# Another order of the same operations in a fused attention and feed-forward kernel

## The chip, the core and the metric

One core of a Trainium2 chip runs the whole kernel. The metric is the device time of one execution in microseconds. Of the core's engines, TensorE (PE) multiplies matrices into PSUM, ScalarE (ACT) applies functions and copies, VectorE (DVE) and GpSimd (POOL) work elementwise, and SyncE (SP) issues the DMAs. Each engine runs its own list of instructions in order; semaphores hold an instruction back until another engine's result is there.

## The reference

For eight sequences of 512 tokens of width 256, one layer of attention, then a network, each with its input added and a layer norm behind it:

```python
h = layernorm(x) * ln_scale + ln_bias
c_q, c_kv = h @ w_down_q.T, h @ w_down_kv.T          # 128 wide
q, k, v = c_q @ w_up_q.T, c_kv @ w_up_k.T, c_kv @ w_up_v.T   # 16 heads of 64
q, k = rope(q), rope(k)
out = softmax(q @ k.T / 8) @ v
x = layernorm(x + (out @ w_out.T + x))
h = silu(x @ w1.T * s1) * (x @ w2.T * s2)
h = gelu(gelu(h @ h1.T * sh1) @ h2.T * sh2)
x = layernorm(x + h @ w3.T * s3)
```

(The reference also picks the 64 highest scores of a row, but no result uses them.)

## The kernel before

Attention runs first for all eight sequences, then the network. The attention function lists, for each engine, one body for a sequence: the first sequence is written out, the next six run in a loop, and the last is written out. A body goes through the 16 heads. What the change touches lies within these bodies.

**A head.** The scores of head h+1 are made while head h is finished. On TensorE, `scores(b, h, pair)` fills two of the four banks of ps_s with four matmuls (L530); in the text S0 and S1 are the two pairs. `transposes(b, h, kt)` turns the exps of one key tile into ps_t by four transposes (L543, called T0 to T3), which has two buffers. `values(b, h, kt)` multiplies the turned exps with v into ps_v (L556 and L557, called V0 to V3), in two parts, since numbers are kept as a rounded part (hi) and its rest (lo). On VectorE, `maxes` (L737) takes a score pair's row maxima; on ScalarE `exps` (L625) makes the exps of the pair from it. ScalarE's `pt_his` (L634) copies a turned tile, rounded, into pt_hi, VectorE's `pt_los` (L743) writes the rest into pt_lo. ScalarE's `copy_pv` (L641, L642) copies the finished ps_v to ua and ub, and GpSimd's `add_parts` (L887) adds these for a pair of heads.

**What waits for what.** T0 of a head waits for that head's four exps. T of key tile kt waits for pt_lo of tile kt-2, V of a tile for its pt_lo, pt_hi of tile kt for V of tile kt-2. Scores wait for the exps of the head before, whose banks they take.

**Side work.** Between these steps, at numbered places, an engine does work for the same, the last or the next sequence. The units, by the names in the tables: `hT` (the normed input turned), `c` (down projections), `qk` (a group of q or k projected, L499), `v` (L490), `rb` (one over the row sums, turned by L506 and multiplied into `at`, L779), `out` (a quarter of the output projection for a half of the heads, L512; added into xr at L785 and L788). All of them use the one bank ps_m: TensorE waits for the eviction of the unit before (`done`) ahead of each. ScalarE evicts qk (L672) and the rounded part of c and v, VectorE the rest. Others are on one engine only: `hi` (L654, the rounded part of a rotated q or k, with `rope_los` on GpSimd, L350, behind it), `rinv` (L750 with a copy at L752), `ln` (a layer norm in six pieces of four steps, all at L180; norm 1 is of the next sequence's xn, norm 2 of the last one's xr) and `look` (two steps at L856, which gather the low bits of the network's weights).

GpSimd runs its own list: it multiplies and combines q or k with the rope table (L333 to L340), writes hl, and adds ua and ub. SyncE's list moves each finished group of q or k, in 16 DMAs each (`moves`, L373 and L376), into the layout that the scores read, loads the next input and weights, and stores x1.

**What sets the order.** Three tables, PE_PLACES, ACT_PLACES and DVE_PLACES, name for each head and place the units to be done there; the loops over heads fix where the places lie between the steps:

```python
place(h, 0); next_scores(h, 0); place(h, 1); transposes(b, h, 0)
place(h, 2); transposes(b, h, 1); place(h, 3); next_scores(h, 1)
...
```

Of the kernel before, what the change touches and what calls it, by code (L numbers as in the profile page):

```python
# [61 lines left out]
def nth(b, key):  # L62
# [24 lines left out]
]  # L87
ACT_PLACES = [
# [16 lines left out]
]  # L105
DVE_PLACES = [
# [12 lines left out]
    {0: [('rinv', 5)], 3: [('rb', 5)], 6: [('look', 2)]},  # L119
    {0: [('out', 0, 0)], 3: [('v', 2, 0)], 6: [('out', 0, 1), ('rinv', 6)]},  # L120
    {3: [('rb', 6)], 6: [('out', 0, 2)]},
    {3: [('v', 3, 0)], 6: [('rinv', 7), ('out', 0, 3)]},
# [89 lines left out]
def attention(nc, x, w_dn, w_upq, w_upk, w_upv, w_o, ln_sb, rope, x1_dram, ident, ident_built, wf, low_bits,  # L212
              w_f32, wf_loaded):
    with ExitStack() as ctx:
# [38 lines left out]
        rinv = sb("rinv", [P, H, TT])  # L253
# [103 lines left out]
        def _(sp):  # L357
# [63 lines left out]
            def body(b, first=False, last=False):  # L421
                if not first and not last:

                    sp.wait_ge(chunk_seen, LOOKS * b + 1)
                    load_xn(b + 1)
                moves(b, 1, 1)
                moves(b, 0, 2)
                moves(b, 1, 2)
                moves(b, 0, 3)
                load_look(b, 0, last)  # L430
                moves(b, 1, 3)
                if not first:
                    store_x1(b - 1)
                load_look(b, 1, last)
                if not last:
                    moves(b + 1, 0, 0)
                load_look(b, 2, last)
                if not first:

                    sp.wait_ge(x1_stored, 16 * b)  # L440
                    load_xr(b)
                if not last:
                    moves(b + 1, 1, 0)
                if not last:
                    moves(b + 1, 0, 1)
# [16 lines left out]
        def _(pe):  # L462
# [112 lines left out]
            def body(b, first=False, last=False):  # L575
# [13 lines left out]
                for h in range(H):  # L589
                    place(h, 0)  # L590
                    next_scores(h, 0)
                    place(h, 1)
                    transposes(b, h, 0)
                    place(h, 2)
                    transposes(b, h, 1)
                    place(h, 3)
                    next_scores(h, 1)
                    place(h, 4)
                    transposes(b, h, 2)
                    place(h, 5)  # L600
                    values(b, h, 0)
                    place(h, 6)
                    values(b, h, 1)
                    place(h, 7)
                    transposes(b, h, 3)
                    place(h, 8)
                    values(b, h, 2)
                    place(h, 9)
                    values(b, h, 3)
                    place(h, 10)  # L610
# [9 lines left out]
        def _(act):  # L620
# [66 lines left out]
            def body(b, first=False, last=False):  # L687
# [19 lines left out]
                for h in range(H):  # L707
                    place(h, 0)
                    copy_prev(h)
                    place(h, 1)  # L710
                    pt_his(b, h, 0)
# [8 lines left out]
                    place(h, 6)  # L720
# [12 lines left out]
        def _(dve):  # L733
# [88 lines left out]
            def body(b, first=False, last=False):  # L822
# [37 lines left out]
                for h in range(H):  # L860
                    place(h, 0)
                    next_maxes(h, 0)
                    pt_los(b, h, 0)
# [19 lines left out]
        def _(pool):  # L883
# [13 lines left out]
            def body(b, first=False, last=False):  # L897
# [5 lines left out]
                combine(pool, nc.gpsimd, b, 0, 2)  # L903
                add_parts(b, 0)
                rope_los(pool, nc.gpsimd, b, 0, 2)
# [7 lines left out]
                combine(pool, nc.gpsimd, b, 0, 3)  # L913
                rope_los(pool, nc.gpsimd, b, 0, 3)
                add_parts(b, 2)
# [11 lines left out]
                add_parts(b, 4)  # L927
                if not last:
                    rope_los(pool, nc.gpsimd, b + 1, 0, 0)
                if not last:  # L930
                    multiply(pool, nc.gpsimd, b + 1, 1, 0, 0)
# [4 lines left out]
                add_parts(b, 5)  # L936
                if not last:
                    rope_los(pool, nc.gpsimd, b + 1, 1, 0)
                if not last:
                    multiply(pool, nc.gpsimd, b + 1, 0, 0, 1)  # L940
# [4 lines left out]
                add_parts(b, 6)  # L945
                if not last:
                    rope_los(pool, nc.gpsimd, b + 1, 0, 1)
                if not last:
                    multiply(pool, nc.gpsimd, b + 1, 1, 0, 1)
# [375 lines left out]
```

## Time and profile before

| what | value |
|---|---|
| median of 3 runs | 1915.22 us (1912.87 to 1925.66) |
| the profiled execution | 1918.88 us, its span 1917.1 us |
| PE busy | 1761.8 us (92%) |
| DVE busy | 1218.3 us (64%) |
| ACT busy | 1241.8 us (65%) |
| POOL busy | 699.3 us (36%) |

The span is the time from the first instruction to the last. An engine's busy time is the union of its instructions. Matmuls overlap in the records, so that a busy PE need not be at its peak. The shares are over the whole span, in which attention and the network have different limits; the stretches by sequence in the rows below separate them.

### The profile page before, as it was taken

What the parts mean: (1) busy time and instruction counts of PE and PEld (TensorE: products, weight loads), DVE (VectorE), ACT (ScalarE), POOL (GpSimd) and SP (SyncE); (2) the same over time, 40 slices, a digit from 0 to 9 for tenths busy, and PEclk for the clock granted to TensorE, in tenths of its full rate; (3) what the DMA queues carried; (4) which work ended last, traced back from release to release, by engine and by line L of the source; (5) the groups of instructions that cost most, each with busy time, mean ns of one, the idle gap of its engine ahead of it and who ended that gap; (6) DMA issues with size and microseconds to landing.
All of it is one profiled execution on the core that took longest, in us unless ns stands there. A gap on an engine that the chain in (4) does not pass through costs nothing. (4 is left out here: it accounts for less than half of the span.)

```text
span 1917.1 us, 28835 instructions
## 1 busy us (share of the span) xinstructions
PE 1761.8 (92%) x8513; PEld 1390.9 (73%) x8513; DVE 1218.3 (64%) x2090; ACT 1241.8 (65%) x2499; POOL 699.3 (36%) x498
## 2 busy tenths in 40 slices
PE   3589999989989999999999988599999999999997
PEld 1367877777767777767777766488888888888886
DVE  4478889799799789799788786423341423334242
ACT  1379888879889788889788886334343443434352
POOL 0266666666667666666666640000000000000000
PEclk7699999999999999999999999699999999999999
DMA  3344535535445436445444455200000000000000
GB/s 126 80 96 109 122 87 130 122 86 130 113 99 136 102 89 151 97 97 134 100 107 125 93 135 205 89 1 0 23 10 13 22 0 22 0 22 0 22 11 12
DMA packets 71171, 149.40 MB, mean 78 GB/s; under 512 B 18448, under 2 KB 32016, under 8 KB 70416
## 3 DMA queue, kind: packets, MB, share of 16 engines
q1 hardware_dynamic: 71056, 148.20, 30.4%
q8 instruction: 31, 0.51, 0.1%
q14 instruction: 84, 0.69, 0.1%
HBM read 39.08 MB, written 8.39 MB: 25 GB/s over the span
## 5 line engine op out<-in xcount | busy, mean ns | idle before, releaser
L743 DVE TENSOR_TENSOR pt_lo<-ps_t,pt_hi 128x512 fp32r<-128x512 f32 x512 | 337.7, 685 | 55.1 <-ACT pt_hi L634 52.8
L625 ACT ACTIVATE ex<-ps_s,negmax 128x512 f32<-128x512 f32 x512 | 348.9, 696 | 31.8 <-DVE negmax L737 31.1
L737 DVE TENSOR_REDUCE negmax<-ps_s 128x2 f32<-128x1024 f32 x256 | 311.5, 1217 | 76.6 <-PE ps_s L530 63.1
L634 ACT ACTIVATE pt_hi<-ps_t 128x512 fp32r<-128x512 f32 x512 | 293.4, 600 | 57.7 <-PE ps_t L543 45.3
L543 PE MATMUL ps_t<-ident,ex 128*128 128x128 f32 x2048 | 294.4, 274 | 15.9 <-DVE pt_lo L743 15.4
L543 PEld LDWEIGHTS ps_t<-ident,ex 128*128 128x128 f32 x2048 | 246.8, 141 | 74.6 <-DVE pt_lo L743 27.9
L530 PE MATMUL ps_s<-k_st,q_st 128*128 128x512 f32 x1024 | 294.7, 410 | 4.0 <-DMA k_st<-hl 4.0
L556 PE MATMUL ps_v<-pt_hi,v_st 128*128 128x512 f32 x512 | 237.7, 464 | 41.3 <-DVE pt_lo L743 39.0
L1205 ACT ACTIVATE whole<-bank,sc 128x512 f32<-128x512 f32 x128 | 88.1, 688 | 263.7 <-PE bank L1088 263.7
L1088 PE MATMUL bank<-act_a,w_r 128*128 128x512 f32 x1024 | 241.2, 396 | 0.0
L1088 PE MATMUL bank<-act_b,w_r 128*128 128x512 f32 x1024 | 241.2, 396 | 0.0
L1088 PEld LDWEIGHTS bank<-act_a,w_r 128*128 128x128 f32 x1024 | 192.9, 188 | 47.1
L1088 PEld LDWEIGHTS bank<-act_b,w_r 128*128 128x128 f32 x1024 | 192.9, 188 | 47.1
L350 POOL TENSOR_TENSOR hl<-rm,hl 128x1024 fp32r<-128x1024 f32 x61 | 145.4, 2384 | 203.5 <-ACT hl L654 203.5
L530 PEld LDWEIGHTS ps_s<-k_st,q_st 128*128 128x128 f32 x1024 | 187.7, 192 | 40.3 <-issue 4.7
L333 POOL TENSOR_TENSOR rm<-rq,cs 128x512 f32<-128x512 f32 x122 | 161.3, 1322 | 150.2 <-DVE hl L350 73.8
L1234 DVE TENSOR_TENSOR act_a<-whole,act_a 128x512 fp32r<-128x512 f32 x128 | 88.1, 688 | 196.4 <-ACT act_a L1184 195.6
L557 PE MATMUL ps_v<-pt_lo,v_st 128*128 128x512 f32 x512 | 202.5, 395 | 0.0
L556 PEld LDWEIGHTS ps_v<-pt_hi,v_st 128*128 128x128 f32 x512 | 96.6, 189 | 96.0 <-DVE pt_lo L743 85.0
L334 POOL TENSOR_TENSOR rm<-rq,cs 128x512 f32<-128x512 f32 x122 | 162.3, 1330 | 0.0
L1234 DVE TENSOR_TENSOR act_b<-whole,act_b 128x512 fp32r<-128x512 f32 x64 | 43.7, 692 | 149.1 <-ACT act_b L1184 149.1
L512 PE MATMUL ps_m<-wo,at 128*128 128x256 f32 x512 | 128.2, 395 | 4.6 <-DVE at L779 3.1
(104 smaller groups left out, 2471.8 us busy)
## 6 DMA issues: line engine op xcount, KB each, us to landing
k_st<-hl SPq DMA_DIRECT2D x512, 128.0 KB, 2.4
q_st<-hl SPq DMA_DIRECT2D x512, 64.0 KB, 2.0
xn<-wf SPq DMA_DIRECT2D x16, 512.0 KB, 4.0
w_f<-wf SPq DMA_DIRECT2D x2, 4096.0 KB, 15.5
xn<-x SPq DMA_DIRECT2D x8, 512.0 KB, 4.0
xr<-x SPq DMA_DIRECT2D x8, 512.0 KB, 4.2
x_dram<-xr SPq DMA_DIRECT2D x8, 512.0 KB, 2.9
xf<-x_dram SPq DMA_DIRECT2D x8, 512.0 KB, 3.3
```

The costliest lines, as they stand in the source:

```text
L333: ops.tensor_tensor(rm[:, 2 * e, :], rq[:, e, :], (cos, sin)[e], ALU.mult)
L334: ops.tensor_tensor(rm[:, 2 * e + 1, :], rq[:, e, :], (sin, cos)[e], ALU.mult).then_inc(rope_mul, 1)
L350: ops.tensor_tensor(hl[:, :, 1, :], rm[:, 0:2, :], hl[:, :, 0, :].bitcast(F32), ALU.subtract).then_inc(rope_lo, 1)
L530: ins = nc.tensor.matmul(ps_s[:, t, :], q_st[:, slot, t * P:(t + 1) * P], k_st[:, slot, part, :], start=part == 0, stop=part == 1)
L543: ins = nc.tensor.transpose(ps_t[:, kt % 2, t * P:(t + 1) * P], ex[:, h % 2, t, kt * P:(kt + 1) * P], ident[:])
L556: nc.tensor.matmul(ps_v[:], v_st[:, kt, h, :], pt_hi[:, kt % 2, :], start=kt == 0, stop=False)
L557: nc.tensor.matmul(ps_v[:], v_st[:, kt, h, :], pt_lo[:, kt % 2, :], start=False, stop=kt == TT - 1).then_inc(pv_done, 1)
L625: nc.scalar.activation(ex[:, h % 2, t, :], ps_s[:, t, :], ACT.Exp, bias=negmax[:, h % 2, t:t + 1], accum_out=rsum[:, h, t:t + 1]).then_inc ...
L634: nc.scalar.activation(pt_hi[:, kt % 2, :], ps_t[:, kt % 2, :], ACT.Copy).then_inc(pt_hi_done, 1)
L737: nc.vector.tensor_reduce(negmax[:, h % 2, 2 * pair:2 * pair + 2], ps_s[:, 2 * pair:2 * pair + 2, :], AX.X, ALU.max, negate=True).then_inc ...
L743: nc.vector.tensor_tensor(pt_lo[:, kt % 2, :], ps_t[:, kt % 2, :], pt_hi[:, kt % 2, :].bitcast(F32), ALU.subtract).then_inc(pt_lo_done, 1)
L1088: ins = nc.tensor.matmul(dst, w, xp, start=k + part == 0, stop=k + part == k_tiles)
```

## The change

The same operations are listed in another order on all engines. In the fixed part of a head, TensorE does T0 first, then S0 and T1, where it did S0, T0 and T1; and T3 goes ahead of V1 instead of behind it. ScalarE does pt_hi of tile 0 ahead of the copies of ps_v, not behind them. VectorE does pt_lo of tile 0 ahead of the first max. The tables put the side work elsewhere. GpSimd does `rope_los` ahead of `add_parts` at four places, and behind it at one. SyncE stores x1 of the last sequence and loads xr ahead of k's last group.

```diff
 PE_PLACES = [
-    {4: [('rb', 7)], 6: [('qk', 0, 0, 2)], 8: [('out', 1, 0)]},
...
+    {3: [('qk', 0, 0, 2)], 6: [('rb', 7)], 8: [('out', 1, 0)], 9: [('qk', 0, 1, 2)]},
...
@@ block.sync, body
-                load_look(b, 0, last)
-                moves(b, 1, 3)
                 if not first:
                     store_x1(b - 1)
+                load_look(b, 0, last)
+                if not first:
+
+                    sp.wait_ge(x1_stored, 16 * b)
+                    load_xr(b)
+                moves(b, 1, 3)
                 load_look(b, 1, last)
...
@@ block.tensor, body
                 for h in range(H):
-                    place(h, 0)
+                    transposes(b, h, 0)
+                    place(h, 1)
                     next_scores(h, 0)
-                    place(h, 1)
-                    transposes(b, h, 0)
                     place(h, 2)
                     transposes(b, h, 1)
...
                     place(h, 6)
+                    transposes(b, h, 3)
                     values(b, h, 1)
-                    place(h, 7)
-                    transposes(b, h, 3)
                     place(h, 8)
@@ block.scalar, body
                     place(h, 0)
+                    pt_his(b, h, 0)
+                    place(h, 1)
                     copy_prev(h)
-                    place(h, 1)
-                    pt_his(b, h, 0)
                     place(h, 2)
...
@@ block.vector, body
                     place(h, 0)
+                    pt_los(b, h, 0)
+                    place(h, 1)
                     next_maxes(h, 0)
-                    pt_los(b, h, 0)
                     place(h, 2)
@@ block.gpsimd, body
                 combine(pool, nc.gpsimd, b, 0, 2)
+                rope_los(pool, nc.gpsimd, b, 0, 2)
                 add_parts(b, 0)
-                rope_los(pool, nc.gpsimd, b, 0, 2)
```

On TensorE, at the beginning of a head (head 2 of the first sequence, with nothing at its places so far), the order before has the next scores, then two transposes:

```order
L530 MATMUL ps_s<-k_st,q_st 128x512 x4
L543 MATMUL ps_t<-ident,ex 128x128 x8
L530 MATMUL ps_s<-k_st,q_st 128x512 x4
L543 MATMUL ps_t<-ident,ex 128x128 x4
L556 MATMUL ps_v<-pt_hi,v_st 128x512
L557 MATMUL ps_v<-pt_lo,v_st 128x512
```

Now the same stretch begins with T0, and T3 stands ahead of the second value product:

```order
L543 MATMUL ps_t<-ident,ex 128x128 x4
L530 MATMUL ps_s<-k_st,q_st 128x512 x4
L543 MATMUL ps_t<-ident,ex 128x128 x4
L530 MATMUL ps_s<-k_st,q_st 128x512 x4
L543 MATMUL ps_t<-ident,ex 128x128 x4
L556 MATMUL ps_v<-pt_hi,v_st 128x512
L557 MATMUL ps_v<-pt_lo,v_st 128x512
L543 MATMUL ps_t<-ident,ex 128x128 x4
```

T0 moved ahead of the scores, and T3 ahead of V1.

On VectorE, in head 2 of the first sequence, the norm of the next input (ln_ names) stands before between the head's own pt_lo, behind its second max:

```order
L737 TENSOR_REDUCE negmax<-ps_s 128x2
L779 TENSOR_TENSOR at<-ps_m,ua 128x512
L743 TENSOR_TENSOR pt_lo<-ps_t,pt_hi 128x512
L180 TENSOR_TENSOR ln_t<-ln_t,ln_vh 128x4
L180 SCALAR_TENSOR_TENSOR ln_y<-ln_t,ln_y 128x4
L180 TENSOR_TENSOR ln_t<-ln_y 128x4
L180 TENSOR_TENSOR ln_t<-ln_t,ln_vh 128x4
L743 TENSOR_TENSOR pt_lo<-ps_t,pt_hi 128x512
```

Now these steps stand behind head 1's last pt_lo, and only the scaling of xn is inside head 2 (line numbers are 3 lower):

```order
L740 TENSOR_TENSOR pt_lo<-ps_t,pt_hi 128x512 x2
L747 RECIPROCAL rinv<-rsum 128x8
L749 COPY rinv_b<-rinv 128x512
L180 TENSOR_TENSOR ln_t<-ln_t,ln_vh 128x4
L180 SCALAR_TENSOR_TENSOR ln_y<-ln_t,ln_y 128x4
L180 TENSOR_TENSOR ln_t<-ln_y 128x4
L180 TENSOR_TENSOR ln_t<-ln_t,ln_vh 128x4
L180 SCALAR_TENSOR_TENSOR ln_y<-ln_t,ln_y 128x4
L180 TENSOR_TENSOR ln_t<-ln_y 128x4
L180 TENSOR_TENSOR ln_t<-ln_t,ln_vh 128x4
L180 SCALAR_TENSOR_TENSOR ln_y<-ln_t,ln_y 128x4
L740 TENSOR_TENSOR pt_lo<-ps_t,pt_hi 128x512
```

Two norm pieces moved from head 2 and the start of head 3 to the border of heads 1 and 2.

On SyncE, in the loop's body, k's last group (k_st), x1's store (x_dram), a weight load for a look (xn<-wf) and the load of xr change places:

```order
+L407 REGISTER_ALU
+L408 ISA
+L408 DMA x_dram<-xr 128x1024
 L413 ISA
 L418 ISA
 L418 DMA xn<-wf 128x1024
+L435 REGISTER_ALU
+L383 ISA
+L383 DMA xr<-x 128x4x256
 L363 REGISTER_ALU
 L376 DMA k_st<-hl 32x1024 x16
```

The store and the load of xr moved ahead of k's sixteen DMAs.

## Rows read from the trace of the kernel before

**Rows 1.** Stretches of the span: sequences two, seven and eight, and the network.
```profile
core 0: us, PE busy (x) PEld busy (x) DVE busy (x) ACT busy (x) POOL busy (x), PEclk, DMA share, GB/s
222.70:361.90 139.20, 131.17 (x698) 103.70 (x697) 121.04 (x198) 117.82 (x258) 91.21 (x64) 1.00 0.47 113
...
919.40:1060.10 140.70, 133.12 (x697) 104.96 (x696) 120.33 (x198) 118.10 (x258) 91.12 (x64) 0.99 0.46 111
1060.10:1188.60 128.50, 117.76 (x638) 93.52 (x637) 102.22 (x163) 106.77 (x233) 52.53 (x37) 1.00 0.46 125
1188.60:1917.10 728.50, 694.39 (x2983) 556.95 (x2981) 249.77 (x525) 295.33 (x436) 1.26 (x1) 0.97 0.06 22
```

**Rows 2.** Who waited for whom from 501.4 to 640.5: us, times, longest.
```profile
PEld ps_v L556 <- DVE pt_lo L743: 8.5, 18, 2.2
```

**Rows 3.** TensorE in order of time, heads 2 and 3 (start, us, instruction).
```profile
519.73 1.09 PE L530 MATMUL ps_s<-k_st,q_st 128*128 128x512 f32 x4
...
531.01 1.09 PE L530 MATMUL ps_s<-k_st,q_st 128*128 128x512 f32 x4
...
534.44 0.60 PE L543 MATMUL ps_t<-ident,ex 128*128 128x128 f32 x4
534.79 0.48 PE L556 MATMUL ps_v<-pt_hi,v_st 128*128 128x512 f32 x1
...
536.24 1.89 PE L512 MATMUL ps_m<-wo,at 128*128 128x256 f32 x8
539.92 0.50 PE L556 MATMUL ps_v<-pt_hi,v_st 128*128 128x512 f32 x1 [1.79 <-DVE pt_lo L743]
```

**Rows 4.** Groups of VectorE from 501.4 to 640.5: busy us, mean ns, idle before.
```profile
L743 DVE TENSOR_TENSOR pt_lo<-ps_t,pt_hi 128x512 fp32r<-128x512 f32 x64 | 42.2, 685 | 5.1 <-ACT pt_hi L634 4.9
L737 DVE TENSOR_REDUCE negmax<-ps_s 128x2 f32<-128x1024 f32 x32 | 38.9, 1217 | 7.7 <-PE ps_s L530 5.3 <-issue 2.3
...
L180 DVE SCALAR_TENSOR_TENSOR ln_y<-ln_t,ln_y 128x4 f32<-128x4 f32 x6 | 3.0, 508 | 0.1
...
L180 DVE TENSOR_SCALAR xr<-xr,ln_mv,ln_y 128x256 f32<-128x256 f32 x4 | 1.4, 409 | 0.0
```

**Rows 5.** VectorE in order of time, norm steps in heads 2 and 3.
```profile
527.47 1.20 DVE L180 SCALAR_TENSOR_TENSOR ln_y<-ln_t,ln_y 128x4 f32<-128x4 f32 x1
...
534.48 3.66 DVE L180 TENSOR_SCALAR xn<-xn,ln_mv,ln_y 128x256 f32<-128x256 f32 x4
```

**Rows 6.** GpSimd in order of time, beside these steps.
```profile
527.37 1.28 POOL L334 TENSOR_TENSOR rm<-rq,cs 128x512 f32<-128x512 f32 x1
...
535.11 1.29 POOL L339 TENSOR_TENSOR rm<-rm 128x512 f32<-128x512 f32 x1
```

**Rows 7.** Looks, ln_y steps and rinv copies of the whole span: ns min/median/max.
```profile
L856 DVE TENSOR_TENSOR low_bits<-low_bits,xn x48: 425/1274/1753, 165.4 to 1165.9; 128x512 int32<-128x512 int32 x40, 128x256 int32<-128x256 int32 x8
...
L180 DVE SCALAR_TENSOR_TENSOR ln_y<-ln_t,ln_y x48: 152/163/1237, 7.5 to 1211.8; 128x4 f32<-128x4 f32 x48
...
L752 DVE COPY rinv_b<-rinv x64: 426/428/1162, 92.9 to 1187.8; 128x512 f32<-128x512 f32 x64
```

**Rows 8.** All engines in order of time, the beginning of head 4.
```profile
540.65 1.06 ACT L654 ACTIVATE hl<-rm 128x1024 fp32r<-128x1024 f32 x1
...
541.45 1.17 PE L530 MATMUL ps_s<-k_st,q_st 128*128 128x512 f32 x4
...
542.46 1.03 PE L543 MATMUL ps_t<-ident,ex 128*128 128x128 f32 x8
...
543.10 1.09 ACT L634 ACTIVATE pt_hi<-ps_t 128x512 fp32r<-128x512 f32 x2 [0.16 <-PE ps_t L543]
...
543.80 1.28 DVE L743 TENSOR_TENSOR pt_lo<-ps_t,pt_hi 128x512 fp32r<-128x512 f32 x2
544.07 0.69 ACT L625 ACTIVATE ex<-ps_s,negmax 128x512 f32<-128x512 f32 x1
```

**Rows 9.** SyncE's issues in order of time, k's move of group 3.
```profile
578.70 10.04 SPq L376 DMA_DIRECT2D k_st<-hl  x16
```

More of the change, by code:

```diff
@@ L70 @@
 PE_PLACES = [
[16 rows of a table removed]
+    {3: [('qk', 0, 0, 2)], 6: [('rb', 7)], 8: [('out', 1, 0)], 9: [('qk', 0, 1, 2)]},
+    {2: [('v', 0, 1)], 6: [('qk', 1, 0, 2)], 9: [('qk', 1, 1, 2)]},
+    {5: [('out', 1, 1)], 8: [('out', 1, 2)]},
[6 rows of a table added]
+    {8: [('out', 0, 0)]},
[3 rows of a table added]
+    {6: [('out', 0, 2)], 8: [('out', 0, 3)]},
+    {2: [('v', 2, 0)], 5: [('qk', 1, 0, 1)], 8: [('rb', 6)], 9: [('qk', 1, 1, 1)]},
+    {8: [('v', 3, 0)]},
 ]
 ACT_PLACES = [
[16 rows of a table removed]
[7 rows of a table added]
+    {},
[5 rows of a table added]
+    {},
+    {0: [('hi', 0, 1)], 2: [('v', 2, 0)], 4: [('qk', 1, 0, 1)], 7: [('qk', 1, 1, 1)]},
+    {7: [('v', 3, 0)]},
 ]
 DVE_PLACES = [
[12 rows of a table removed]
[L119 to L122, printed above, removed]
[9 rows of a table added]
+    {0: [('rinv', 4)], 6: [('out', 0, 0), ('look', 0)]},
+    {4: [('rb', 4)]},
+    {3: [('rinv', 5)], 6: [('out', 0, 1)]},
+    {0: [('look', 1)], 4: [('rb', 5)], 6: [('v', 1, 0)]},
+    {4: [('out', 0, 2)], 6: [('rinv', 6)]},
+    {0: [('out', 0, 3), ('look', 2)], 2: [('v', 2, 0)], 5: [('rb', 6)]},
+    {6: [('rinv', 7), ('v', 3, 0)]},
 ]
@@ L437, in body @@
                 load_look(b, 2, last)
-                if not first:
-                    sp.wait_ge(x1_stored, 16 * b)
-                    load_xr(b)
                 if not last:
@@ L719, in body @@
                     pt_his(b, h, 3)
-                    place(h, 6)
                     next_exps(h, 1)
@@ L913, in body @@
                 combine(pool, nc.gpsimd, b, 0, 3)
+                add_parts(b, 2)
                 rope_los(pool, nc.gpsimd, b, 0, 3)
-                add_parts(b, 2)
                 multiply(pool, nc.gpsimd, b, 1, 0, 3)
@@ L926, in body @@
                     combine(pool, nc.gpsimd, b + 1, 0, 0)
-                add_parts(b, 4)
                 if not last:
                     rope_los(pool, nc.gpsimd, b + 1, 0, 0)
+                add_parts(b, 4)
                 if not last:
@@ L935, in body @@
                     combine(pool, nc.gpsimd, b + 1, 1, 0)
-                add_parts(b, 5)
                 if not last:
                     rope_los(pool, nc.gpsimd, b + 1, 1, 0)
+                add_parts(b, 5)
                 if not last:
@@ L944, in body @@
                     combine(pool, nc.gpsimd, b + 1, 0, 1)
-                add_parts(b, 6)
                 if not last:
                     rope_los(pool, nc.gpsimd, b + 1, 0, 1)
+                add_parts(b, 6)
                 if not last:
```

73 rows, old and new, of tables (ACT_PLACES, DVE_PLACES, PE_PLACES) are left out of this document.

## Prediction

> **What bounds the kernel now.** I read the stretches by sequence first [rows 1], where each row has its length, then busy time and count of PE, PEld, DVE, ACT and POOL. From the second to the seventh sequence attention takes 222.7 to 1060.1, six times 139.6 us (the first and the last of the six are shown). The eighth takes 128.5 and the network behind it 728.5, which the change does not touch. In the second sequence VectorE is busy 121.0 us and ScalarE 117.8 of 139.2. TensorE's 131.2 overstate it, as its matmuls overlap: by the distance of their starts it is about 124.5, worked out below. So three engines are 85 to 89% full and none of them bounds the stage by its sum; what bounds it are heads in which one engine's work is bunched, and the hand-offs inside a head. Next the waits: TensorE stands mostly for VectorE, in one sequence 18 times for pt_lo ahead of a value product, 8.5 us in sum [rows 2]. The longest is in head 3, where the products stood 1.79 us [rows 3]; by the starts of their scores head 2 takes 11.3 us (519.73 to 531.01) and head 3 10.4 (to 541.45) [rows 3, 8]. What VectorE did meanwhile was norm work: four scalings of xn took 3.66 us in one piece [rows 5], while those of xr, with GpSimd between operations, take 0.41 each [rows 4]. At 527.47 a step on four columns took 1.20 us; it began 0.10 us behind a GpSimd multiply of 1.28, and another GpSimd operation stood beside the scalings [rows 5, 6]. Its median is 0.16 [rows 7]. The stretch that GpSimd gives VectorE is by sequence: xn 3.7 less 1.4, ln_y 3.0 less 6 x 0.16, a like sum for ln_t, and six looks whose median of 1.27 stands against a least of 0.43 [rows 4, 5, 7]: some 10 us of the 121, and in lumps.
>
> **Prices.** TensorE [rows 3]: a matmul of 512 columns starts 0.23 behind the one before ((1.09 - 0.40) / 3), so a score pair is 0.92, a value pair 0.46, a qk or v 0.7; four transposes take 0.35, and the first product behind them is 0.09 longer (0.48 for 0.39), 0.44 together, as for rb or hT; out is 1.7 (8 x (1.89 - 0.39) / 7), and c, with as many columns, 1.7. A head without side work is 8 x 0.23 + 4 x 0.44 + 8 x 0.23 = 5.4; sixteen of them, and a sequence's 16 qk, 8 v, 8 out, 8 rb, 2 hT and 2 c, are the 124.5. ScalarE [rows 8]: pt_hi 0.60 alone, 0.49 in a pair (0.55 taken), an exp 0.67, each copy of ps_v 0.6 by the shape of pt_hi: 6.1 a head; qk, v or c 0.6 likewise, hi 1.06. VectorE [rows 4]: 4 x 0.64 + 2 x 1.22 = 5.0 a head; at, v, c or hT 0.7 to 0.8 by the shape of pt_lo, out 0.4 by half its width, rinv 0.65 with its copy of 0.43 [rows 7], a norm piece 0.4 to 0.8 (of 256 columns 1.4), a look's two steps 1.4.
>
> **The change by loads.** No operation comes or goes; side work goes to other heads and places. I add up each engine's load by head from the tables and take the largest of the three as the head's time, since a head hands everything over to the next. Before, with the stretches as measured, heads 0 to 15 give 8.3, 8.2, 10.0, 10.6, 7.8, 8.4, 11.1, 9.2, 7.9, 7.1, 8.4, 8.7, 9.7, 7.8, 8.9, 7.8: together 139.9, where the trace has 139.6. Heads 3, 6, 7, 11 and 12 are VectorE's. By the new tables the norm pieces stand mostly at a head's end or start, two outs share a head (2, 13), and the heads give 8.9, 8.5, 8.9, 7.6, 9.0, 7.4, 9.6, 7.1, 9.0, 7.5, 7.8, 8.4, 7.8, 8.9, 9.0, 6.7: together 132.1, without stretch. That is the floor.
>
> **The change by hand-offs.** T0 now waits for the last exp of its own head with nothing in front of it, where it had the next scores before. From the start of T0 to pt_hi is 0.64 us, to pt_lo 1.34 [rows 8]; with the exp's end 0.13 ahead, ScalarE stands 0.8 us at each border between heads unless a unit lies there. Thirteen of the sixteen borders have one (a copy of 0.6, a hi of 1.06, or both), so 3 x 0.8 + 9 x 0.2 = 4.2 us a sequence are new idle time of ScalarE, most of it in heads where another engine is longer. At the same border VectorE has 2 us (the last pt_lo ends 1.3 behind its pt_hi, the next one begins 3.3 behind it), and that is where norm pieces and looks now stand. With these prices I followed all sixteen heads, wait by wait as the code has them, counting from a head's first pt_hi.
>
> Head 2 loses nothing: T0 -0.64, scores to 0.66, T1 to 1.04, scores to 1.96, T2 to 2.34, out to 4.05, V0 to 4.5; pt_lo 0 ends at 1.34, the xn scaling at 2.74, the max at 3.96, pt_lo 1 at 4.6; T3 to 5.1, V1 to 5.55, out to 7.3; the out sum at 5.0 lets the second max end at 6.2; pt_lo 2 and 3 end at 6.9 and 7.5, V2 and V3 at 7.8 and 8.2, and the next pt_hi stands at 8.8. That is TensorE's load, 8.9.
>
> Head 8 loses: qk runs from 1.0 to 1.7, but hi and the copies of ps_v are ahead of its copy, which ends at 3.36; only then may v start, as both use ps_m, and v's copy ends at 4.9, so the exps begin at 4.9 and not at 2.8; v's subtract ends at 5.7, the max at 6.9, rb's multiply at 7.6, and only then the next qk starts, at 7.7; V3 ends at 9.4. The head takes 10.1 against a load of 9.0.
>
> All heads so: 9.5, 8.1, 8.8, 8.2, 9.0, 8.7, 8.8, 7.6, 10.1, 7.4, 8.3, 7.6, 8.3, 8.6, 8.9, 7.5, together 135.4, 3.3 over the loads. I take 135.4, as it has the waits in it; the floor of 132.1 and the sum before bound it, and the slower rival below goes beyond. On the DMA queue x1 is stored and xr loaded ahead of k's move of group 3 instead of behind it: that move waits for GpSimd's hl, which my walk has at 74 us of the sequence; 10 us of issue follow [rows 9], and head 11's scores want it at 95. That costs nothing as long as it starts before 82.
>
> **The sum.** 139.6 - 135.4 = 4.2, for six sequences 25. The first, whose start waits for the first moves, and the last, which lacks the next one's projections, I take at 2 each: 29. The profiled execution took 1918.9 us (span 1917.1 and 1.8 around it), so 1889.9; the median of the runs shown is 3.7 lower, which makes 1886.
>
> **A rule on the same rows.** A GpSimd multiply of 1.28 us made a step of 0.16 last 1.20, while pt_lo, with one input in PSUM, stays at 0.685 in the mean of 64 [rows 4 to 6]. The Trainium skill, page "SBUF — State Buffer", section "Who interferes with whom", says that VectorE's second port pair is shared with GpSimd and locked for a whole instruction, and that whichever issues first makes the other stand; the trace agrees. By that rule a moved look that starts under a GpSimd operation would still pay that operation's whole rest.
>
> **The rivals.**
> *Loads alone decide* (chance 0.22): a wait inside a head is taken up by its neighbours, 132.1 a sequence. Six times 7.5, and 5 at each end, are 55: 1860. For it: before, the sum of the largest loads came within 1 us of the trace, though that order has waits too. Against: head 8's chain over one bank.
> *The stretch stays* (0.23): pieces and looks meet GpSimd at their new places as well. In my walk GpSimd is between operations for the pieces of heads 1, 2, 5 and 7, but two looks end within 1 us of its next start, and four of the eight rinv copies fall under its multiplies. If half of the 10 us comes back in heads that VectorE then leads, 135.4 becomes 139 to 140 and nothing is gained: 1905 to 1918. Border units that come late from TensorE would end here too: T0 and ScalarE then stand 0.8 us at each border, on ScalarE's 117.8 at most 131.
> *One bank for all side work* (0.13, slower): every rb, qk, v, out, c and hT goes through ps_m, and eight heads (0, 1, 4, 6, 8, 10, 12, 14) now have two or three of them close together with an eviction between. Head 8 paid 1.1 over its load. If the other seven pay as much, 7.7 on 135.4 make 143.1, 3.5 over before: 21 for six and 5 for the ends, 1941. It decides from four such heads on, as 4 x 1.1 is the 4.2 gained. For it: the exps of head 8 start 2 us late by it. Against: in most of those heads a value product stands between.
>
> **How the numbers follow.** The forecast's case has 0.42; its own range, 1.5 us either way in a sequence, is 1875 to 1898. A measurement of this kernel can tell about 1% from no change, 1896 and 1934. Faster: 0.22 and nine tenths of 0.42, 0.60; same: the rest of that and 0.23, 0.27; slower: 0.13. The range that leaves out 2 in 10 goes from 1852, below the loads' case, to 1922, above the stretch's.
>
> **What would show it.** Right: six sequences of 134 to 137 us; xn scalings near 0.41 and ln_y near 0.16; TensorE's waits for pt_lo halved; heads 2 and 3 under 9 us; T0 standing for exps under 0.5 us a head; head 8 the longest. Wrong: looks and pieces as long as before, or TensorE standing for evictions of ps_m (rq, at, v_st, xr) by more than 4 us a sequence, or scores of head 11 waiting for k's move.

## The result, and the profile after

The changed kernel takes 1906.21 us in the median of 8 runs (1901.85 to 1908.79), the kernel before 1915.24 beside it: a ratio of 0.994, 95% interval 0.9918 to 0.9962. That is 9 us less, where 29 were forecast. The profiled execution of after took 1903.6 us (span 1901.7), 15.3 less than that of before; the one of before lies 3.7 above its median, this one 2.6 below.

Stretches of after, columns as in [rows 1]: sequences two to seven together, one of them, the last, and the network.

```profile
222.50:1044.30 821.80, 791.54 (x4177) 612.41 (x4176) 669.17 (x1177) 713.20 (x1550) 541.31 (x384) 1.00 0.48 115
...
496.10:633.20 137.10, 131.93 (x698) 102.02 (x696) 111.30 (x197) 118.91 (x261) 90.18 (x64) 1.00 0.48 114
...
1044.30:1176.50 132.20, 118.11 (x638) 91.56 (x636) 100.39 (x163) 106.86 (x236) 52.29 (x37) 1.00 0.42 115
1176.50:1901.70 725.20, 689.52 (x2983) 553.82 (x2981) 249.87 (x526) 294.67 (x436) 1.26 (x1) 0.98 0.06 23
```

The six take 821.8 for 837.4: 15.6 less and not 25, 137.0 each and not 135.4. The last takes 132.2 for 128.5 [rows 1]: 3.7 more and not 2 less. The first ends at 222.5 for 222.7. The network, which is the same code, took 725.2 for 728.5; in the runs below it took 724 to 731 whatever the order, so its 3.3 are no gain of the change.

Groups of VectorE from 496.1 to 633.2, against [rows 4]:

```profile
L740 DVE TENSOR_TENSOR pt_lo<-ps_t,pt_hi 128x512 fp32r<-128x512 f32 x64 | 43.0, 685 | 17.9 <-ACT pt_hi L632 14.7 <-issue 2.8
...
L180 DVE TENSOR_SCALAR xn<-xn,ln_mv,ln_y 128x256 f32<-128x256 f32 x4 | 1.4, 407 | 0.0
...
L180 DVE SCALAR_TENSOR_TENSOR ln_y<-ln_t,ln_y 128x4 f32<-128x4 f32 x6 | 1.0, 162 | 0.3
```

The looks of sequences two to seven, least, median and longest in ns, against [rows 7]:

```profile
L853 DVE TENSOR_TENSOR low_bits<-low_bits,xn x36: 424/684/693, 309.0 to 1029.3; 128x512 int32<-128x512 int32 x30, 128x256 int32<-128x256 int32 x6
```

The stretch that GpSimd gave VectorE is gone, as forecast: a scaling of xn takes 0.41 us, ln_y 0.16, a look 0.68 (at most 0.69), and VectorE is busy 111.3 us a sequence and not 120 to 121. What VectorE gained it now spends standing: 14.7 us a sequence for pt_hi (4.9 before). The waits of the same stretch:

```profile
PEld ps_v L556 <- DVE pt_lo L740: 5.7, 15, 0.7
...
DVE pt_lo L740 <- issue: 2.8, 1, 2.8
...
ACT hl L652 <- DMA k_st<-hl: 0.9, 1, 0.9
```

TensorE's standing for pt_lo fell from 8.5 to 5.7 [rows 2], less than by half. Two rows stand out, one wait each in a sequence: VectorE 2.8 us for nothing that the profile shows (2.3 ahead of a max in [rows 4]), and, new, ScalarE for a move from hl. The first is the border between two turns of the loop; all engines in order of time there (the next sequence begins at 633.41):

```profile
633.18 0.60 ACT L663 ACTIVATE v_st<-ps_m 128x512 fp32r<-128x512 f32 x1
...
633.41 0.60 PE L543 MATMUL ps_t<-ident,ex 128*128 128x128 f32 x4
...
633.88 0.69 DVE L769 TENSOR_TENSOR v_st<-ps_m,v_st 128x512 fp32r<-128x512 f32 x1 [0.53 <-ACT v_st L663]
...
635.55 0.60 ACT L632 ACTIVATE pt_hi<-ps_t 128x512 fp32r<-128x512 f32 x1 [1.77 <-PE ps_t L543]
...
637.45 0.69 DVE L740 TENSOR_TENSOR pt_lo<-ps_t,pt_hi 128x512 fp32r<-128x512 f32 x1 [2.88 <-issue]
...
638.20 0.66 PE L543 MATMUL ps_t<-ident,ex 128*128 128x128 f32 x4 [1.20 <-DVE pt_lo L740]
```

T0 ends at 634.0, yet ScalarE takes its result 1.5 us later (0.6 to 1.0 at the loop's other four jumps), and VectorE's pt_lo 0 follows pt_hi 0 by 1.3 us where it follows by nothing inside a sequence. From T0 to pt_lo 0 pass 4.0 us (3.8 to 4.3 at the five jumps); head 4 of before takes 1.3 from T0 to pt_lo [rows 8].

Each head by the distance of its first pt_hi to the next head's, in us (fourth sequence; the walk's numbers from the prediction; "written" is the run unrolled_after below, with the loop written out):

```
head        0    1    2    3    4    5    6    7    8    9   10   11   12   13   14   15
walk      9.5  8.1  8.8  8.2  9.0  8.7  8.8  7.6 10.1  7.4  8.3  7.6  8.3  8.6  8.9  7.5
after   11.09 8.23 8.99 8.42 8.85 8.11 9.02 7.34 10.15 8.09 7.33 7.85 7.96 8.91 8.76 8.52
written  9.55 8.21 9.00 8.42 9.03 8.30 8.74 7.34 10.15 9.07 7.33 7.92 7.92 8.91 8.78 7.01
```

Heads 1 to 14 of after are within 1 us of the walk each, and 0.4 below it in sum. Over a border with a jump, head 15 and the next sequence's head 0 take 18.9 to 19.4 us together, for the walk's 17.0; over the borders ahead of the second and of the last sequence, which no jump precedes, 16.6. (The 19.6 in some expectations is the two heads of one sequence.)

### The profile page after: what moved, and what is told of

Read it like the earlier page. It is cut to its first block and busy times, and to the rows that moved or that the text cites. A ratio compares the mean times of both kernels' runs of the same rounds, so it can differ in the third digit from the quotient of the medians.

```text
span 1901.7 us, 28823 instructions
## 1 busy us (share of the span) xinstructions
PE 1758.9 (92%) x8513; PEld 1371.6 (72%) x8513; DVE 1158.9 (61%) x2090; ACT 1247.0 (66%) x2499; POOL 692.2 (36%) x498
## 5 line engine op out<-in xcount | busy, mean ns | idle before, releaser
L740 DVE TENSOR_TENSOR pt_lo<-ps_t,pt_hi 128x512 fp32r<-128x512 f32 x512 | 343.9, 685 | 155.3 <-ACT pt_hi L632 141.0
L632 ACT ACTIVATE pt_hi<-ps_t 128x512 fp32r<-128x512 f32 x512 | 299.4, 599 | 97.7 <-PE ps_t L543 68.2
L543 PE MATMUL ps_t<-ident,ex 128*128 128x128 f32 x2048 | 311.7, 275 | 12.7 <-DVE pt_lo L740 12.6
L530 PE MATMUL ps_s<-k_st,q_st 128*128 128x512 f32 x1024 | 300.1, 415 | 4.0 <-DMA k_st<-hl 4.0
L556 PE MATMUL ps_v<-pt_hi,v_st 128*128 128x512 f32 x512 | 243.3, 475 | 24.3 <-DVE pt_lo L740 22.6
L333 POOL TENSOR_TENSOR rm<-rq,cs 128x512 f32<-128x512 f32 x122 | 158.2, 1297 | 113.2 <-DVE hl L350 76.1
L530 PEld LDWEIGHTS ps_s<-k_st,q_st 128*128 128x128 f32 x1024 | 177.8, 191 | 29.5 <-issue 4.7
L334 POOL TENSOR_TENSOR rm<-rq,cs 128x512 f32<-128x512 f32 x122 | 157.8, 1294 | 0.0
L885 POOL TENSOR_TENSOR ua<-ua,ub 128x512 f32<-128x512 f32 x64 | 82.1, 1283 | 139.3 <-ACT ub L640 139.3
```

What stands on the lines that cost most here:

```text
L333: ops.tensor_tensor(rm[:, 2 * e, :], rq[:, e, :], (cos, sin)[e], ALU.mult)
L334: ops.tensor_tensor(rm[:, 2 * e + 1, :], rq[:, e, :], (sin, cos)[e], ALU.mult).then_inc(rope_mul, 1)
L530: ins = nc.tensor.matmul(ps_s[:, t, :], q_st[:, slot, t * P:(t + 1) * P], k_st[:, slot, part, :], start=part == 0, stop=part == 1)
L543: ins = nc.tensor.transpose(ps_t[:, kt % 2, t * P:(t + 1) * P], ex[:, h % 2, t, kt * P:(kt + 1) * P], ident[:])
L556: nc.tensor.matmul(ps_v[:], v_st[:, kt, h, :], pt_hi[:, kt % 2, :], start=kt == 0, stop=False)
L632: nc.scalar.activation(pt_hi[:, kt % 2, :], ps_t[:, kt % 2, :], ACT.Copy).then_inc(pt_hi_done, 1)
```

## The experiments

Theory A: the stretch is gone and the walk holds inside a sequence; what it left out is the jump back of the loop. Against it stood: one bank for all side work (C, G); GpSimd's order, and the chain of hl and its moves (F, H, I); the norm work beside the critical path. "Looped sequences" are means over windows between last value products, from the third sequence on unless said. A ratio is that of a run's median to the median of the kernel before beside it, with its 95% interval; the ratio of after is 0.994.

**Norm places of after in the order of before** (the rest as before; the piece that scales xn stands one place later, behind pt_lo 0 and the max):

```
 DVE_PLACES of before, its 'ln' and 'look' keys at after's heads and places, e.g.
-    {0: [('rinv', 2), ('ln', 2, 2), ('hT', 1)], 3: [('rb', 2)], 6: [('ln', 2, 3)]},
+    {0: [('ln', 2, 2), ('ln', 2, 3), ('ln', 2, 4), ('rinv', 2), ('hT', 1)], 3: [('rb', 2)]},
```

> The order of before on all engines, but VectorE's norm pieces and looks stand in the heads and places of after. Theory A (VectorE's stretched norm work was what made heads 3, 6, 7, 11 and 12 long): VectorE's busy time of a looped sequence falls from 120 us to some 112, and the looped sequences from 139.5 to 136.5-138; ratio 0.988-0.995. Rival B (the gain comes from the other order of transposes, scores and side units, the stretch lies beside other work): VectorE's busy time falls or not, the looped sequences stay at 139-140.5; ratio 0.997-1.005.

Measured: 2003.4 us, ratio 1.0424 (1.0395 to 1.0452); looped sequences 153.8, VectorE busy 124 in the one from 531.7. Both missed. The scalings of xn met GpSimd at their new place again, TensorE stood for pt_lo behind them, and then went on at half clock:

```profile
556.52 3.67 DVE L180 TENSOR_SCALAR xn<-xn,ln_mv,ln_y 128x256 f32<-128x256 f32 x4
...
560.85 0.50 PE L556 MATMUL ps_v<-pt_hi,v_st 128*128 128x512 f32 x1 [2.95 <-DVE pt_lo L743]
...
562.57 3.42 PE L512 MATMUL ps_m<-wo,at 128*128 128x256 f32 x8 [0.56 <-DVE at L779]
```

The out of eight matmuls took 3.42 us for 1.89 [rows 3]; heads 2 and 6 took 16.5 and 15.3 us. So a place is good only with the order around it: the norm places alone lose 14 us a sequence, where VectorE's load alone would have them gain. Which other part of the new order (T0 and T3 moved ahead, the places of the side work, GpSimd's or SyncE's list) brings how much was not tried one by one; k's move of group 3 begins 77.3 us into its sequence before and after, so that the new place of x1's store and xr's load moved nothing there. The reverse (before's norm places in after's order) was not tried, as hT's transposes in head 3 stand there ahead of the last piece.

**One norm piece moved inside a head:**

```
-    {1: [('ln', 1, 5)], 3: [('out', 1, 1)]},
+    {3: [('out', 1, 1)], 5: [('ln', 1, 5)]},
```

> The order of after, with the piece of the first norm that scales xn moved inside head 2, from between pt_lo 0 and the max to behind pt_lo 2, where GpSimd is at work. Theory S (it is the stretch beside GpSimd that costs, not the four scalings): the four take 3.6 us and not 1.37, heads 2 and 3 together grow by 1 to 2.3, looped sequences 138-139.3; ratio 0.999-1.005. Rival (they lie beside other work at that place too): within 0.5 us of 137.0; ratio 0.993-0.996.

Measured: 1947.1 us, ratio 1.0144 (1.0119 to 1.0169); looped sequences 142.6, heads 2 and 3 together 22.96 for 17.41. Theory S, at over twice its price. VectorE, GpSimd and TensorE in order of time, then the granted clock (the column behind POOL's) by the microsecond:

```profile
542.23 4.46 DVE L180 TENSOR_SCALAR xn<-xn,ln_mv,ln_y 128x256 f32<-128x256 f32 x4
...
547.34 0.51 PE L556 MATMUL ps_v<-pt_hi,v_st 128*128 128x512 f32 x1 [3.66 <-DVE pt_lo L740]
...
549.41 2.05 PE L530 MATMUL ps_s<-k_st,q_st 128*128 128x512 f32 x4
```

```profile
547.00:548.00 1.00, 0.66 (x3) 0.51 (x4) 0.62 (x2) 0.00 (x0) 0.92 (x2) 0.99 0.44 105
548.00:549.00 1.00, 1.00 (x7) 1.00 (x6) 0.00 (x0) 0.06 (x1) 1.00 (x1) 0.50 0.39 92
...
550.00:551.00 1.00, 1.00 (x4) 0.81 (x3) 1.00 (x2) 0.48 (x1) 0.40 (x1) 0.50 0.34 80
...
552.00:553.00 1.00, 1.00 (x8) 0.86 (x7) 1.00 (x2) 0.80 (x2) 0.00 (x0) 1.00 0.28 66
```

Four scalings take 4.46 us for 1.37, 3.1 more; TensorE stands 3.66 and then runs at 1.2 GHz until 551, so that four score matmuls take 2.05 for 1.17. So the two heads pay 3.1 for the stretch and, by subtraction, 2.4 for what follows it.

**The v of head 8 in head 9:**

```
 PE   head 8 -5: [('v', 0, 0)]   head 9 +5: [('v', 0, 0)]
 ACT  head 8 -3: [('v', 0, 0)]   head 9 +5: [('v', 0, 0)]
 DVE  head 8 -3: [('v', 0, 0)]   head 9 +5: [('v', 0, 0)]
```

> The order of after, with the v of head 8 moved to head 9 behind T2 on all three engines. Rival G (one bank for all side work decides: qk, v and rb follow each other there in head 8): head 8 falls from 10.15 us to 8.7-9.2 and the looped sequences from 137.0 to 135.8-136.2; ratio 0.989-0.992. Theory F (heads 8 and 9 end when hl in head 10 may start, and that stands for k's move): head 8 falls as much, head 9 grows by 0.7-1.3, looped sequences 136.6-137.2; ratio 0.993-0.995.

Measured: 1918.9 us, ratio 1.0009 (0.9996 to 1.0021); looped sequences 139.8. Head 8 took 9.82 for 10.15, heads 9 and 10 9.34 and 9.06 for 8.09 and 7.33. Neither: the one bank gives 0.3 us in head 8 (rb's multiply then stands 0.81 for GpSimd's sum), and out in head 9 came later by v, so that the look behind it fell under GpSimd:

```profile
590.76 3.48 DVE L853 TENSOR_TENSOR low_bits<-low_bits,xn 128x512 int32<-128x512 int32 x2
```

Beside it GpSimd's subtraction of hl ran from 590.97 for 2.73 us. A look's two steps take 1.4 undisturbed, and head 10 grew by 1.7. This is the case that the prediction named with the Trainium skill, page "SBUF — State Buffer", section "Who interferes with whom": what stands second stands for the rest of the other's instruction. The run agrees: the subtraction, which began 0.21 behind the look's first step, took 2.73 for 2.39, and the look's second step ended 0.54 behind it.

**The loop written out, of after and of before:**

```
-            with eng.Fori(1, NB - 1) as b:
+            for b in range(1, NB - 1):
```

> The order of after, with the loop over the six middle sequences written out, so that no engine jumps back. Theory A: head 0 falls from 11.1 us to about 9.5, the looped sequences from 137.0 to 134.3-135.5, and T0 to pt_lo 0 from 4.0 us to 1.4 there; ratio 0.985-0.990. Rival C (one bank for all side work makes head 0 long): 136.5-137.2, ratio 0.993-0.996. If the longer program itself costs time (code has to be fetched), every sequence grows by like amounts, and heads 1 to 15 show it too.

> The order of before, with the loop over the six middle sequences written out. Theory A (the jump costs the new order more, as it stands on ScalarE and VectorE one behind the other between T0 and pt_lo 0, while before the scores, the copies of ps_v and the first max lie over it): the sequences go from 139.5 to 138.7-139.5 only; ratio 0.996-1.000. Rival E (the jump costs both orders alike, some 1.5 us a sequence): 137.5-138.3; ratio 0.990-0.995.

Measured: after 1897.5 us, ratio 0.9879 (0.9856 to 0.9901), the fastest of all; before 1914.9, ratio 0.9989 (0.9972 to 1.0005). Sequences two to seven of each:

```profile
221.00:1034.30 813.30, 789.68 (x4177) 613.03 (x4176) 677.80 (x1177) 712.78 (x1550) 540.62 (x384) 1.00 0.48 116
```

```profile
222.10:1059.30 837.20, 793.89 (x4178) 625.62 (x4177) 724.40 (x1178) 708.58 (x1548) 546.31 (x384) 0.99 0.47 113
```

Without jumps after takes 135.55 a sequence, where the walk has 135.4, and the old order 139.5 as with them. So the five jumps cost after 8.5 us in six sequences, 1.4 a sequence, and before nothing on the whole. The borders show them larger: from 19.0 to 16.6 us in after, from 17.6 to 18.0 down to 16.2 in before; other heads take the rest back. In after these are heads 5 and 9 above all, 8.7 each in the mean of the third to the seventh sequence for 8.1 (head 9 of the fourth is 9.07 for 8.09, as hl there stands 1.83 for k's move; the chain of hl is below). In before heads 2 and 3 take 22.9 to 23.8 together in three of the six sequences, with a granted clock of 0.93 to 0.94, and 21.5 to 22.2 in the others; with the loop one of six ran at 0.93. Head 9 took 8.6 in two, for 7.5. That the old order lost nothing by its jumps is thus a balance of two effects.

**Other instructions first behind the jump:** in head 0 of the looped sequences the scores, the copies of ps_v and the first max ahead of T0, pt_hi 0 and pt_lo 0.

```
+                    if h == 0 and not first and not last:
+                        next_maxes(h, 0)
                     pt_los(b, h, 0)
```

> The order of after, but in head 0 of the six looped sequences the next scores, the copies of ps_v and the first max stand ahead of T0, pt_hi 0 and pt_lo 0, as before. Theory A (the jump back of the loop stands twice in series between T0 and pt_lo 0, since pt_hi 0 and pt_lo 0 are the first instructions of their engines behind it): head 0 falls from 11.1 us to 9.5-10.3 and the looped sequences from 137.0 to 135.5-136.5; ratio 0.989-0.993. Rival C (head 0 is long for its four side units over one bank, the jump lies beside them): looped sequences at 137 or above; ratio 0.994 or more.

Measured: 1906.2 us, ratio 0.993 (0.9909 to 0.9951), looped sequences 137.4. Theory A missed: over the border heads 15 and 0 take 18.5 to 20.5, for 18.9 to 19.4. ScalarE's first copy stands 1.65 us behind the jump, VectorE's first max begins 2.8 behind v's subtract. The wait belongs to the jump and not to what stands behind it. Rival C, four side units over one bank in head 0, has its 137 here, but unrolled_after rules it out: with the same units head 0 takes 9.55 there.

**Two sequences in a turn:** two jumps back are left of five (the expectation counts turns).

```
-            with eng.Fori(1, NB - 1) as b:
-                body(b)
+            with eng.Fori(0, (NB - 2) // 2) as i:
+                body(2 * i + 1)
+                body(2 * i + 2)
```

> The order of after, with two sequences in a turn of the loop: three jumps and not six. Theory A (each jump costs 1.5 to 2.5 us): the sequences behind a jump at 137.0, the others at 135.0-135.5, in sum 5 to 7 us less; ratio 0.990-0.992. Rival (it is the writing out as such, not the jump): as unrolled_after in all, or as after in all.

Measured: 1908.5 us, ratio 0.9943 (0.9922 to 0.9964): no gain over after, against theory A. Sequences without a jump ahead take 135.9 and 136.1, with one 141.2:

```profile
357.40:493.30 135.90, 131.32 (x698) 102.14 (x696) 112.83 (x197) 118.65 (x261) 89.89 (x64) 1.00 0.49 116
493.30:634.50 141.20, 133.68 (x697) 103.36 (x696) 111.73 (x197) 118.80 (x259) 90.23 (x64) 0.99 0.47 112
```

```profile
496.50 1.11 PE L544 MATMUL ps_t<-ident,ex 128*128 128x128 f32 x4 [2.86 <-issue]
```

A jump over twice the code costs 5.1 us (141.2 less 136.1), as TensorE itself stands 2.86 there; its T0 and scores then take 1.11 and 2.06 us for 0.60 and 1.17. One of the two queues that bring instructions carries more: of after, then of this run (packets, MB, share):

```profile
q8 instruction: 31, 0.51, 0.1%
```

```profile
q8 instruction: 83, 1.36, 0.3%
```

Where they fall tells more. From 363 to 1040 us after has no packet on queue 8 and these on the other; this run has both:

```profile
q14 instruction: 52, 0.43, 0.2%
```

```profile
q8 instruction: 33, 0.54, 0.3%
q14 instruction: 51, 0.42, 0.2%
```

In after, 4 of the 52 come in the 6 us from 633 on, around one border. The packets as such do not cost: written out, queue 8 brings 60 packets in all, and that run is the fastest.

The Trainium skill, page "Runtime: NRT & Kernel Launch", section "Instruction fetch mechanics", says that code is fetched ahead in order only, and that a jump to what an engine no longer holds stands for a fetch. These rows agree: VectorE is idle 2.7 to 3.2 us at after's jumps and ScalarE 0.8 to 1.8; TensorE stands only with the long body, the one in which queue 8 goes on bringing packets. Which packet an engine stood for, no row names.

**What stands last ahead of the jump:** v of head 15 and rinv 7 earlier, and, as control, rinv 7 alone.

```
 v_early:    PE 15 {2: [('v', 3, 0)]}   ACT 15 {2: [('v', 3, 0)]}   DVE 15 {2: [('v', 3, 0)], 3: [('rinv', 7)]}
 rinv_early: DVE 15 {3: [('rinv', 7)], 6: [('v', 3, 0)]}
```

> The order of after, with the v of head 15 behind the first scores of that head (as head 14 has it) and rinv 7 behind pt_lo 1, so that pt_lo 3 is VectorE's last instruction ahead of the jump. Theory J (VectorE stands 2.8 us from its last instruction of a turn to its first of the next, whichever they are, and in after that last one is v's subtract, 1.2 us behind pt_lo 3): VectorE's first pt_lo of the next turn comes 1 to 1.7 us earlier by T0, heads 15 and 0 together fall from 19.6 to 18.0-18.7 us, the looped sequences behind a jump from 137.0 to 135.5-136.2; ratio 0.988-0.991. Rival K (ScalarE's pt_hi 0 behind its own jump decides, or the hl chain takes the gain back): looped sequences at 136.7 or above, ratio 0.993-0.996. A look or piece that falls under GpSimd would show as an operation stretched to over twice its least.

> The order of after, with rinv 7 alone moved ahead in head 15; v's subtract stays VectorE's last instruction. Theory J: VectorE's last instruction ends when it did, as it waits for v's copy, so nothing moves: heads 15 and 0 together 19.3-19.8, looped sequences 136.8-137.3; ratio 0.993-0.996. Rival L (any earlier instruction of VectorE at the border helps): 136.5 or less.

Measured: 1913.0 us, ratio 0.9972 (0.9957 to 0.9987), looped sequences 137.8; the control 1907.8, 0.9937 (0.9916 to 0.9959), 137.5. J is not shown. Head 0 falls to 9.41, and pt_lo 0 follows pt_hi 0 at once, at 640.12; but in the control, where v's subtract is still the last, head 0 falls to 9.48 and pt_lo 0 follows by 0.25 us. In both, pt_hi 0 itself came later: ScalarE stood 2.40 ahead of it in v_early, 1.0 of it behind T0's end, and 2.53 in the control (1.77 in after). And in both rinv's copy, now under GpSimd, was stretched: in v_early it took 1.39, TensorE stood 2.13 for pt_lo behind it and was granted 0.56 from 637 to 640, and head 15 took 10.24. The borders of v_early take 19.3 to 20.1, those of the control 19.1 to 19.9. What the jump would cost with VectorE's end earlier and no stretch stays open.

**hl's place on ScalarE:** of the next q, group 0, later in head 10; and of k, group 3, earlier, at the end of head 7, with and without the loop.

```
 hl_later    head 10  -    {0: [('hi', 0, 0)], 3: [('qk', 1, 0, 0)]},
                      +    {3: [('qk', 1, 0, 0)], 5: [('hi', 0, 0)]},
 hl_earlier  head 7   -    {},
                      +    {7: [('hi', 1, 3)]},
             head 8   -    2: [('hi', 1, 3), ('qk', 0, 0, 0)]
                      +    2: [('qk', 0, 0, 0)]
```

> The order of after, with ScalarE's hl of the next sequence's q, group 0, in head 10 behind pt_hi 2 and not ahead of pt_hi 0. Theory F (that hl overwrites what k's move of group 3 reads, so it stands for the landing of a move that now starts 5 us later; 0.9 us a sequence): heads 9 and 10 together fall by 0.5-1 us, the looped sequences from 137.0 to 136.0-136.5, no wait of hl for k_st; ratio 0.990-0.993. Rival H (GpSimd's chain behind hl is what is short of time: its multiplies, hl and the moves all come 4 us later): heads 11 to 15 take more, looped sequences 137.0-138.

> The order of after, with ScalarE's hl of k, group 3, at the end of head 7 and not behind the copies of ps_v in head 8. Theory I (head 8 is long because rb's multiply stands for GpSimd's sum, which stands behind hl's subtraction, and k's move, for which hl in head 10 stands, starts from it too): head 8 falls from 10.15 us to 8.8-9.4, heads 9 and 10 together by 0.4-0.8, head 7 grows by 0.3-0.7, looped sequences from 137.0 to 135.5-136.3; ratio 0.988-0.992. Rival G (one bank: qk, v and rb one behind the other): head 8 stays above 9.7, looped sequences 136.5-137.5. A look or norm piece that falls under GpSimd by the shift would show as an operation stretched to over twice its least, and could take back 1 to 2 us.

> hl_earlier with the loop written out. Theory A with I (the jump and the hl chain are costs apart): looped sequences at 133.0-134.5, median 1883-1892, ratio 0.982-0.987. Rival (one hides the other, as hl in head 10 stands for a move either way): 135 or more, ratio 0.987-0.990.

Measured: hl_later 1947.3 us, 1.015 (1.0126 to 1.0174), looped sequences 143.7; hl_earlier 1926.6, 1.0043 (1.0028 to 1.0058), 140.0; written out 1917.3, 1.0001 (0.9984 to 1.0018), 138.6. All three missed their ratios. In hl_later hl no longer stands for k's move and head 9 fell to 7.37, as theory F has it; what differs from before by 5 us is hl, which after has 4.8 us earlier in its sequence, and not the move. But head 10 took 14.3: the sum of ua and ub stands behind hl's subtraction on GpSimd, and VectorE's multiply stood 5.15 us for it, pt_lo 2 behind it. In hl_earlier head 8 took 9.6 or 11.2 in turn, and head 7 took 10.0 for 7.34: hl there stands 2.33 for the landing of q's move. Theory I missed the wait on that side. The chain in after, of the DMA queue, ScalarE and GpSimd in order of time:

```profile
557.76 10.01 SPq L373 DMA_DIRECT2D q_st<-hl  x16
...
569.81 1.06 ACT L652 ACTIVATE hl<-rm 128x1024 fp32r<-128x1024 f32 x1
570.95 2.39 POOL L350 TENSOR_TENSOR hl<-rm,hl 128x1024 fp32r<-128x1024 f32 x1 [5.37 <-ACT hl L652]
573.37 10.05 SPq L376 DMA_DIRECT2D k_st<-hl  x16
585.25 1.06 ACT L652 ACTIVATE hl<-rm 128x1024 fp32r<-128x1024 f32 x1 [0.86 <-DMA k_st<-hl]
```

One buffer hl goes through hl, its subtraction, 16 moves and their landing, 15.4 us from one to the next; eight a sequence would by this pair be 124 of its 137, an estimate. Where two follow at that distance, ScalarE stands.

**The last sequence in the order of before**, first without GpSimd's order, then with it:

```
+                if last:
                     for h in range(H):
                         place(h, 0)
                         next_scores(h, 0)
                         place(h, 1)
                         transposes(b, h, 0)
...
+                else:
```

> The order of after in the first seven sequences; the last one has the order and places of before on TensorE, ScalarE, VectorE and the DMA queue (GpSimd's stays). Theory A (without the next sequence's projections the new borders lie empty, and the order of before is the better one there): the last sequence takes 128-129 us instead of 132.2, the looped ones stay at 137.0; ratio 0.992. Rival D (the last sequence's loss comes from where the sequence ahead of it leaves the engines, or from the norm work): it stays at 131 or more; ratio 0.994.

> As last_as_before, and the last sequence has GpSimd's order of before too, so that the sum of ua and ub in head 2 no longer stands behind hl's subtraction. Theory A (the last sequence's loss lies in its own order, and the 14.15 us of head 2 came from GpSimd's order being mixed with the rest): head 2 at 10-10.5, the last sequence at 127.5-129; ratio 0.988-0.991. Rival D (the last sequence's loss is handed over by the sequence ahead): 131 or more.

Measured: 1903.3 us, 0.9904 (0.9881 to 0.9926), last sequence 132.0; then 1902.5, 0.9914 (0.9888 to 0.994), last sequence 130.7. Heads 4, 8 and 13 return to 7.05, 7.40 and 7.52 (8.84, 10.59 and 8.92 in after): the new order does lose there. In the first run head 2 took 14.15, as the multiply stood 2.74 for GpSimd's sum behind hl, and TensorE fell to half clock; with GpSimd's order 10.03, but head 3 took 11.4, as ScalarE stood 3.3 for q's move from hl. At 130.7 neither forecast holds: the new order inside the last sequence accounts for 1.5 of its 3.7. With the loop written out and the new order kept it takes 130.5, so what it is handed by the sequence ahead counts too, as D has it. That the chain of hl comes in another phase from a sequence in the new order is my reading, not shown.

## Why the prediction was wrong

- *Prices and hand walk*: right for the inside of a sequence, 135.4 for 135.55 measured without jumps, and heads 2 and 3 came to 8.99 and 8.42. That the sum is so close is in part luck: written out, head 9 of the fourth sequence is 1.7 over the walk, head 10 1.0 and head 15 0.5 under. The loads' 139.9 for 139.6 was luck by head: heads 6 and 12 of before take 7.8 and 7.6 where the loads had 11.1 and 9.7, head 7 11.2 for 9.2.
- *The sum, "139.6 - 135.4 = 4.2, for six sequences 25"*: this step failed. The 135.4 is a walk without the loop's jump back, and it was taken from the 139.6 of a trace with the jump. In [rows 4] the jump's wait stood already: negmax, "<-issue 2.3". Written out, the difference is (837.2 - 813.3) / 6 = 4.0; with the loop it is 2.6, so the 25 came to 15.6. Written out, after gains 8.5 us, most of the 9.6 that the six fell short. The old order's 139.6 would have stood without jumps too (139.5), so what was left out is the jump's price in the new order. The rest of the miss is 5.7 in the last sequence and 1.8 in the first, less the network's 3.3; and the median of after lies 2.6 above its profiled run where the forecast took 3.7 off.
- *The last sequence, "I take at 2 each"*: this was given no working, and the sign was wrong, +3.7 for -2. Empty borders, which give nothing to fill T0's 0.8 us, explain little (heads 10 and 11 take 7.34 and 7.36 for 7.12 and 7.00); heads 4, 8 and 13 lost 1.8, 3.2 and 1.4, and heads 2, 3 and 7 gained 5.2. By the runs above the order inside it is 1.5 of the 3.7; the cause of the rest stays open. The first sequence's 2 did not show either.
- *k's move "costs nothing as long as it starts before 82"*: it began at 77.3 of its sequence and the scores of head 11 did not stand; but hl in head 10 did, 0.9 us, as it overwrites what the move reads. The move began no later than before; hl begins at 89.2 and not at 94.0. I priced one reader of the queue and not the owner of the buffer.
- *Head 8*: 10.15 for 10.1, the longest but head 0; the number held partly by luck, as the chain over the bank was to cost 1.1 and only 0.3 us came back without v.
- *The stretch*: right in after, and its rival's mechanism returned in five runs, whenever a piece, a look or rinv's copy slid under GpSimd. One reading was off: the looks' least of 0.43 is of the 256 columns, and a step of 512 takes 0.68; the "some 10 us" came all the same (121 to 111.3).
- *One bank* did not decide, though its sign came: TensorE's weights for ps_m stood 7.3 us a sequence for evictions (the largest for at, 2.5, and v_st, 1.2), over the 4 that I had set; but 7.1 of these stay in unrolled_after, which reaches the walk's time, and the old order had 5.0.

## What to carry to other kernels

A walk through a loop's body must be closed over its back edge before it is set against a trace. Look for it at the border of two turns, not in the sum: before took 17.6 to 18.0 us there with the jump and 16.2 without, while its sequences took 139.5 either way. A buffer that is filled, moved and refilled is a resource with a load of its own (here, by estimate, 124 of 137 us), to be summed like an engine's. An order that avoids collisions between two engines holds only at its own phase: of nine small edits to it none gained over after by more than the intervals, four lost 0.7 to 2.1% beyond them, and only removing the jumps gained.

## What the runs showed of the hardware

Around a jump back VectorE stood 2.3 to 3.2 us and ScalarE 0.8 to 1.8 in the loops over one sequence, TensorE not at all; it stood 2.9 once the body held two sequences, and only then did instruction queue 8 go on bringing packets through the loop (33 for none from 363 to 1040 us). And a collision costs more than its stretch: after TensorE had stood 3.66 us, its granted clock was 0.50 (1.2 GHz) for three microseconds, and 3.1 us of stretch made a head and its neighbour 5.5 us longer.
